# Scores of four heads in four row tiles, Q and K in one bank, and a last layer in output halves

**Trace summary.** One profiled execution on the slowest core, in us unless ns is written; L12 is line 12 of the kernel. 1 busy time (PEld: TensorE's weight loads), 2 busy tenths in 40 slices (PEclk: granted clock), 3 DMA queues, 4 the chain that ended last, 5 costly groups with the idle time before them and its releaser, 6 DMA issues.

```text
span 270.4 us, 4035 instructions; the slowest of 8 cores (267.2 to 270.4 us)
## 1 busy us (share of the span) xinstructions
PE 244.6 (90%) x1465; PEld 187.0 (69%) x1465; DVE 216.7 (80%) x330; ACT 145.2 (54%) x283; POOL 136.7 (51%) x81
## 2 busy tenths in 40 slices
PE   0279999999979999999999999999899999997991
PEld 0268988888867877887878778788656544575780
DVE  0789799999928698898999999999989940799421
ACT  1235471633187468685896758865775720570500
POOL 4142470892917719955880799399279600003000
PEclk9999999999997999999999999999999999999997
DMA  9678834032232320222034020120580440003522
GB/s 160 171 188 240 304 87 136 22 87 78 78 88 79 79 78 4 87 78 81 1 89 156 0 76 22 72 79 0 143 325 3 76 79 2 0 0 52 105 81 82
DMA packets 12120, 24.12 MB, mean 89 GB/s; under 512 B 6176, under 2 KB 6176, under 8 KB 12096
## 3 DMA queue, kind: packets, MB, share of 16 engines
q1 hardware_dynamic: 11456, 21.58, 26.0%
q0 software_dynamic: 640, 2.23, 5.7%
HBM read 22.75 MB, written 1.05 MB: 88 GB/s over the span
## 4 chain that ended last, share of the span: by engine, by line
PE 75%; DVE 12%; ACT 5%; issue 4%; DMA 2%; POOL 0%; DVEq 0%
PE k_ps L1110 18%; PE pt_ps L1146 6%; PE q_ps L1110 6%; PE second_ps L1130 5%; PE second_ps L1250 4%; PE pt_ps L1193 4%; PE second_ps L1193 4%; PE second_ps L1232 4%; PE tr_ps L1157 4%; PE first_ps L1127 3%; DVE ln_bn L780 2%; PE tr_ps L1173 2%; PE q_ps L1193 2%; PE first_ps L1193 2%; PE tr_ps L1193 2%
## 5 line engine op out<-in xcount | busy, mean ns | idle before, releaser
L545 POOL TENSOR_SCALAR look<-masks,lut_diff,lut 128x1024 f32<-128x1024 uint16 x41 | 91.8, 2252 | 24.8 <-DVE masks L870 23.6
L854 DVE COPY_PREDICATED ffn_w<-masks,look 128x1024 int32<-128x1024 uint16 x24 | 42.4, 1765 | 4.8 <-ACT ffn_w L636 4.0
L854 DVE COPY_PREDICATED look<-masks,look 128x1024 int32<-128x1024 uint16 x24 | 39.4, 1641 | 1.3
L654 ACT ACTIVATE probs<-probs,neg_max 128x256 f32<-128x256 f32 x64 | 38.6, 610 | 1.2 <-DVE neg_max L830 1.1
L662 ACT ACTIVATE turned_probs<-pt_ps 128x768 f32<-128x768 f32 x32 | 25.9, 809 | 17.9 <-PE pt_ps L1146 17.4
L1110 PE MATMUL k_ps<-xT_hi,w_hi 128*128 128x512 f32 (+1 forms) x72 | 29.4, 409 | 0.0
L545 POOL TENSOR_SCALAR ffn_w<-masks,lut_diff,lut 128x1024 f32<-128x1024 uint16 x5 | 10.3, 2057 | 34.4 <-DVE masks L870 34.4
L1146 PE MATMUL pt_ps<-ident,probs 128*128 128x128 f32 x192 | 26.3, 273 | 1.5 <-ACT turned_probs L662 1.5
L1110 PE MATMUL k_ps<-xT_hi,w_lo 128*128 128x512 f32 (+1 forms) x72 | 27.3, 380 | 0.0
L1110 PE MATMUL k_ps<-xT_lo,w_hi 128*128 128x512 f32 (+1 forms) x72 | 27.1, 377 | 0.0
L1146 PEld LDWEIGHTS pt_ps<-ident,probs 128*128 128x128 f32 x192 | 22.2, 141 | 5.6 <-issue 3.9
(11 more groups left out here) (208 smaller groups left out, 550.6 us busy)
## 6 DMA issues: line engine op xcount, KB each, us to landing
early<-w_chunks SPq DMA_DIRECT2D x16, 512.0 KB, 3.8
w_raw<-w_chunks SPq DMA_DIRECT2D x12, 512.0 KB, 3.6
ffn_w<-x SPq DMA_DIRECT2D x4, 512.0 KB, 5.8
late<-w_chunks SPq DMA_DIRECT2D x2, 512.0 KB, 6.3
last<-w_chunks SPq DMA_DIRECT2D x2, 512.0 KB, 9.1
late<-x SPq DMA_DIRECT2D x2, 512.0 KB, 9.8
late<-bo POOLq DMA_DIRECT2D x2, 512.0 KB, 6.2
late<-fbias POOLq DMA_DIRECT2D x2, 512.0 KB, 5.2
```

The costliest lines, as they stand in the source:

```text
L545: pool.tensor_scalar(look_buffer(o, j).bitcast(F32), low_bit, lut_diff[:, o, j:j + 1], lut[:, o, 2 * j:2 * j + 1], ALU.mult, ALU.add).then ...
L654: act.activation(row, row, ACT.Exp, scale=-1.0, bias=neg_max[s // 2 % 2][:, t, s % 2:s % 2 + 1], accum_out=sums[g % 2][:, t, h:h + 1]).the ...
L854: counted(dve.copy_predicated(look_buffer(o, dst), masks[:, plane], look_buffer(o, src)))
```

**Starting point.**

| | us |
|---|---|
| median of 3 runs | 271.52 |
| lowest, highest | 270.44, 271.53 |
| profiled execution | 272.18 |
| its span, slowest core | 270.4 (cores 267.2 to 270.4) |
| TensorE busy | 244.6 (90%) |
| VectorE busy | 216.7 (80%) |
| ScalarE busy | 145.2 (54%) |
| GpSimd busy | 136.7 (51%) |
| chain of waits, by engine | PE 75%, DVE 12%, ACT 5%, issue 4% |

**Computes.**

```python
def _L0_attn_ref(x, Wq, bq, Wk, bk, Wv, bv, Wo, bo):
    q = (x @ Wq.T + bq).reshape(b, l, h, hd).transpose(0, 2, 1, 3)
    ...
    scores = jnp.einsum('bhqd,bhkd->bhqk', q, k) / math.sqrt(hd)
    scores = jnp.where(causal, scores, -jnp.inf)
    att = jax.nn.softmax(scores, axis=-1)
    out = jnp.einsum('bhqk,bhkd->bhqd', att, v)
    return out.transpose(0, 2, 1, 3).reshape(b, l, d) @ Wo.T + bo

def _L0_ffn_ref(x, qweight, lut4, lut8, bias):
    mask = jnp.linalg.norm(x, axis=-1) > 64.0
    w_l = dequant_kbit(qweight, lut4, 4)
    w_h = dequant_kbit(qweight, lut8, 8)
    ...
    return jnp.where(mask[..., None], y_h, y_l) + bias

x = x + _L0_attn_ref(_layernorm(x), ...)
x = x + _L0_ffn_ref(_layernorm(x), ...)
```

**Modification.**

- Scores: for each group of four heads the four products of the first token tile (256 columns each) go to four row tiles and four banks in one go, and one slot later the four of the second tile (512 columns each). VectorE's maxima follow in the same order, four at a time. The probabilities have five rows of room in place of four.
- Q and K projections use one bank (k_ps) by turns, so each waits until ScalarE has copied the one before. The freed bank holds scores.
- Exponentials of head s + 1 are taken before ScalarE copies the turned probabilities of head s.
- Look-ups: 27 before the slots in place of 25, 5 in four slots in place of 7; 3 for each slot after the heads.
- Last layer: its weights are split in 16 pieces (an input chunk of 128 for one half of the outputs), those of the first half from slot 28 on; products run the first output half of both tiles, then the second, with the order of TensorE's pieces below. VectorE's eight first low parts stand ahead of the layernorm of the first tile.
- The squares for the norm and the order of stores follow.

```diff
-CHUNKS = F_CHUNK + KT
-PAIRS_LATE = RING + 4
+PIECES = 2 * KT
+PIECE_PAIRS = (0, 1, 2, 3, 5, 6, 4, 0)
...
-STEPS_FIRST = 4 * STEPS
+STEPS_FIRST = 4 * STEPS - STEPS_SLOT // 2
+ROWS = 5
...
-DQ_BEFORE = DQ_FIRST * DQ_OPS - 5
+DQ_BEFORE = DQ_FIRST * DQ_OPS - 3
 LOOKS_BEFORE_LOW = 5
-DQ_FOUR_SLOTS = 7
+DQ_FOUR_SLOTS = 5
+DQ_SLOT_LATE = 3
...
+def ffn_piece(n):
+
+    m = n - F_CHUNK
+    return (PIECE_PAIRS[m // 2], slice(m % 2 * 512, m % 2 * 512 + 512), m % KT,
+            slice(m // KT * OTILES // 2, (m // KT + 1) * OTILES // 2))
...
-    return min(DQ_BEFORE + DQ_FOUR_SLOTS * (s + 1) // 4, OTILES * DQ_OPS)
+    heads, rest = min(s + 1, HEADS), max(s + 1 - HEADS, 0)
+    return min(DQ_BEFORE + DQ_FOUR_SLOTS * heads // 4 + DQ_SLOT_LATE * rest, OTILES * DQ_OPS)
...
-        OUT_BANKS = (4, 5, 0, 1)
+        SCORE_BANKS = (0, 1, 6, 4)
+        OUT_BANKS = (5, 4, 0, 1)
...
-            return q_ps[:, 0:QN] if m == Q else k_ps[:, :]
+            return k_ps[:, 0:QN] if m == Q else k_ps[:, :]
...
+            def exponentials(s):
                 exponential(s, 0)
                 exponential(s, 1)
-            keep_projected(1, K)
+
+            exponentials(0)
             for s in range(SLOTS):
+                if s % GH != GH - 1 and s < HEADS:
+                    exponentials(s + 1)
...
-            def maximum(s):
-
-                if s == 0:
+            def maximum(g, t):
+
+                if g == 0:
                     dve.wait_ge(consts, 5)
                     dve.wait_ge(blocks_loaded, OWN * 16)
-                if s % 2 == 0 and s >= TURNED:
-
-                    for t in range(OWN):
-                        dve.wait_ge(exp_done[t], s - 2)
-                if s >= TURNED:
-                    dve.wait_ge(probs_turned, s - TURNED + 1)
-                for t, cols in enumerate((slice(0, QN), slice(QN, QN + SEQ))):
-                    dve.wait_ge(scores_done[t], s // 2 + 1 if t == 0 else s // 2 * 2 + 2)
-                    src = first_ps[:, s % 2 * QN:(s % 2 + 1) * QN] if t == 0 else banks[s % 2]
-                    dve.tensor_tensor_reduce(probs[:, s % TURNED, cols], src,
+                if g >= 2:
+
+                    dve.wait_ge(exp_done[t], (g - 1) * GH)
+                dve.wait_ge(scores_done[t], (g + 1) * GH)
+                cols = slice(0, QN) if t == 0 else slice(QN, QN + SEQ)
+                for h in range(GH):
+                    s = g * GH + h
+                    if s >= ROWS:
+                        dve.wait_ge(probs_turned, s - ROWS + 1)
+                    src = banks[SCORE_BANKS[h]]
+                    dve.tensor_tensor_reduce(probs[:, s % ROWS, cols], src[:, 0:QN] if t == 0 else src,
                                              hidden[:, :, :].rearrange("p t c -> p (t c)")[:, cols], -1.0, UNSEEN,
-                                             ALU.add, ALU.min, neg_max[s // 2 % 2][:, t, s % 2:s % 2 + 1])\
-                        .then_inc(max_done, 1)
+                                             ALU.add, ALU.min, neg_max[g % 2][:, t, h:h + 1])\
+                        .then_inc(max_done[t], 1)
...
+                for number, kind, index in fills_of_slot.get(s - 1, []):
                     if kind == "group":
                         dve.wait_ge(inv_spread, index + 1)
                         dve.tensor_tensor(attT[:, index, :], tr_ps[:, 0:QN], attT[:, index, :], ALU.mult)\
                             .then_inc(tr_free, 1)
+                if s < HEADS:
+                    look_up(min(dq_until(s - 1) + 1, dq_until(s)))
+                if s % GH >= 2 and s + GH < HEADS:
+                    maximum(s // GH + 1, s % GH - 2)
+                if s % GH == GH - 1 and s < HEADS:
+                    inverse(s // GH)
...
+            for n in range(F_CHUNK, F_CHUNK + KT):
+                split_lo(dve, n)
             x1_statistics(0)
             x1_normalize(0)
...
-                        if g == 1:
-
-                            pe.wait_ge(v_copied, m + 1)
-                        elif g > 1:
-
-                            pe.wait_ge(qk_kept, qk_count(g - 1, m))
+                        if n > 2:
+
+                            pe.wait_ge(qk_kept, n)
+                        elif n == 2:
+
+                            pe.wait_ge(v_copied, 1)
...
-            def scores(pair):
-
-                g, h = divmod(2 * pair, GH)
+            def scores(g, t):
+
                 pe.wait_ge(qk_kept, qk_count(g, K))
-                if pair == 0:
+                if t == 1:
+
+                    pe.wait_ge(max_done[0], (g + 1) * GH)
+                elif g == 0:
                     pe.wait_ge(v_copied, 5)
                 else:
 
-                    pe.wait_ge(max_done, 4 * pair)
-
-                def product(e, t):
-                    rows_of = slice((h + e) * HD, (h + e + 1) * HD)
+                    pe.wait_ge(max_done[1], g * GH)
+                for h in range(GH):
+                    rows_of = slice(h * HD, (h + 1) * HD)
                     qs, ks = qk[rows_of, g % 2, t * P:(t + 1) * P], qk[rows_of, g % 2, QN:QN + SEQ]
+                    bank = banks[SCORE_BANKS[h]]
                     if t == 0:
-                        return pe.matmul(first_ps[:, e * QN:(e + 1) * QN], qs,
-                                         ks.rearrange("r (t c) -> r t c", c=P)[:, 0:TILES:2, :],
-                                         start=True, stop=True)
-                    return pe.matmul(banks[e], qs, ks, start=True, stop=True)
-
-                product(0, 0).then_inc(strip_done, 1)
-                product(1, 1).then_inc(scores_done[1], 1)
-                product(0, 1).then_inc(scores_done[1], 1)
-                pe.wait_ge(strip_done, pair + 1)
-                product(1, 0).then_inc(scores_done[0], 1)
+                        bank = bank[:, 0:QN]
+                        ks = ks.rearrange("r (t c) -> r t c", c=P)[:, 0:TILES:2, :]
+                    pe.matmul(bank, qs, ks, start=True, stop=True).then_inc(scores_done[t], 1)
...
+            scores(0, 0)
+            project(3 * STEPS, 3 * STEPS + STEPS // 2)
+            scores(0, 1)
+            project(3 * STEPS + STEPS // 2, STEPS_FIRST)
...
+            for n in range(F_CHUNK, F_CHUNK + KT + 2):
+                token_layer(n, 0)
             turn_x1(1)
-            last_step(KT - 2, 0)
+            for n in range(F_CHUNK + KT + 2, F_CHUNK + KT + 6):
+                token_layer(n, 0)
             pe.wait_ge(x_lo_done, 2 * (TILES + OWN))
-            for kt in range(KT):
-                if kt == 4:
-                    last_step(KT - 1, 0)
-                last_step(kt, 1)
-                if kt == 3:
+            for n in range(F_CHUNK, F_CHUNK + KT):
+                token_layer(n, 1)
+            for n in range(F_CHUNK + KT + 6, F_CHUNK + PIECES):
+                token_layer(n, 0)
+            for n in range(F_CHUNK + KT, F_CHUNK + PIECES):
+                token_layer(n, 1)
+                if n == F_CHUNK + KT:
```

More of the change, by code:

```diff
@@ L252, in build @@
         w_lo += [xT_pairs[1], xT_pairs[3], w_parts[:, 1], w_stack[:, 1]]
-        neg_max = [sb(f"neg_max{i}", [P, OWN, 2]) for i in range(2)]
+        neg_max = [sb(f"neg_max{i}", [P, OWN, GH]) for i in range(2)]
         sums = [sb(f"sums{i}", [P, OWN, GH]) for i in range(2)]
@@ L280, in build @@
         y = [spent[:, t * D:(t + 1) * D] for t in range(OWN)]
-        squares = [spent[:, (OWN + t) * D:(OWN + t + 1) * D] for t in range(OWN)]
+        squares = [look[t][:, :].bitcast(F32) for t in range(OWN)]
         norm_sq = sb("norm_sq", [P, OWN])
@@ L286, in build @@
         flag = look[2][0:1, 36:37]
-        x1n = [look[t][:, :].bitcast(F32) for t in range(OWN)]
+        x1n = [spent[:, (OWN + t) * D:(OWN + t + 1) * D] for t in range(OWN)]
         def spans_last(columns):
@@ L384, in qk_parts_of_slot @@
         def qk_parts_of_slot(s):
-            return [(g, m) for g in range(2, GROUPS) for m in (Q, K)
-                    if slot_of_step((2 * g + m + 1) * STEPS - 1) + (2 if m == Q else 1) == s]
+            return [divmod(n, 2) for n in range(3, 2 * GROUPS) if 2 * n - 6 == s]
         def qk_count(g, m):
@@ L409, in split_lo @@
             eng.wait_ge(w_hi_done, n + 1)
[L410 to L415, removed]
+            if n < F_CHUNK:
+                hi, lo, raw = w_hi[pair_home(n)], w_lo[pair_home(n)], raw_chunk(n)
+            else:
+                pair, cols, kt, tables = ffn_piece(n)
+                hi, lo = (a[pair][:, cols].rearrange("p (o i) -> p o i", i=P) for a in (w_hi, w_lo))
+                raw = ffn_w[:, tables, kt, :]
+            eng.tensor_tensor(lo, raw, hi.bitcast(F32), ALU.subtract).then_inc(w_lo_done[by_vector(n)], 1)
         def look_buffer(o, i):
@@ L508, in _ @@
                     load_late((s - HEADS + 6) // 2)
-            for t in range(OWN):
-                for half in range(HALVES):
+            for half in range(HALVES):
+                for t in range(OWN):
                     cols = slice(half * 512, (half + 1) * 512)
```

(134 more changed lines are left out.)

33 lines of the change are left out of this document (14 added, 19 removed).

**Effect.** Run time went up by 1.7%.

The changed kernel takes 276.15 us (median of 4 runs, 275.75 to 276.43) against 271.52 us before; the ratio is 1.0166, with a 95% interval of 1.0129 to 1.0203. It is slower by 4.6 us, where 267.5 us (260.5 to 273.5) was forecast.

The account below looks back on a forecast made before the run. TensorE was taken to set the head stage's pace, with VectorE nearly full. 271.5 - 11 (heads) + 8.5 (tail) - 0.6 (last sum) gave about 268.4, lowered to 267.5 us for small waits; range 260.5 to 273.5.

Parts of the forecast that it names:

- The heads gain 11 us: Head stage: scores about 1.5 us less in each of eight groups, 12 us, less 1 to 2 us for the shared bank.
- Four row tiles did overlap: Scores: four heads' 256-column products together in about 0.45 us, 512-column ones in 0.9; 1.35 to 1.5 us against 2.98.
- the bank that Q and K share: Projections in the heads: each waits for ScalarE's copy, mostly covered by scores and transposes; 1 to 2 us lost.
- small waits in the heads: Head stage: exponentials taken a slot ahead remove small waits, moving the forecast from about 268.4 to 267.5 us.
- Five look-ups just let VectorE keep the pace: Head stage: VectorE can't keep TensorE's new pace with seven look-ups in four heads; with five, about 1.4 us each, it just does.
- The look-ups end 19 us after the last head: Tail: GpSimd's eight last-table entries take 15 us from about the last head's end, then three selections of 1.3; 3 us before.
- Low parts, layernorm and transposes then take 14 us: Tail after look-ups: eight half pieces, 5 us, and layernorm, 5.6 us; last layer starts about 33 us after heads, 23 before.
- The tail loses 8.5 us, less 0.6: Tail: last layer starts 10 us later against the heads, early splits and ordered halves return 1.5, one add fewer 0.6.
- The way to slower that was named, tiles that don't overlap beyond two: Scores: heads gain only their stalls while the tail loses 8 us, about 277 us; slower by over 0.5% had chance 0.18.

**Why the prediction was wrong.**

The forecast was 267.5 us, faster than the 271.5 of before; measured were 276.15 us, 4.6 us slower.

**The main cause.** The look-ups that build the second layer's weights form a serial path through VectorE and GpSimd to the second layer. The change cut them from seven to five in four head slots and left thirteen for after the heads. The last look-up ended at 231.6 us in place of 219.0, and TensorE stood idle 12.6 us for it. With six in four slots, and nothing else different, the kernel took 266.51 us, 9.6 us less; the look-ups ended at 219.3 us and the heads no later. With seven it took 274.0 us, as VectorE was full and the last head came at 220.3 us in place of 205.3. The cut of look-ups alone, made in the kernel before, took 289.74 us where that kernel took 272.0.

**The heads gain 11 us: right to within 1 us.** The last head's transposes started at 205.3 in place of 215.3 us, 10.0 sooner. Four row tiles did overlap: 1.65 us for four heads where 1.35 to 1.5 was forecast and 2.98 measured before, so 1.33 us in each of eight groups, 10.6 us where 12 was forecast. For the bank that Q and K share the profile shows 3.1 us of waits in all, where 1 to 2 was forecast. 10.6 less 3.1 is 7.5. Eight of the 56 weight transposes that TensorE made ahead of the last head now come behind it, about 0.9 us; where the rest of the 10.0 comes from no run separates. That the sum came out so near is in part luck. The forecast took another 0.9 us off for small waits in the heads; the 10.0 us are all that the heads gave, against 11.9.

**Five look-ups just let VectorE keep the pace: wrong, and this is the step that hid the result's cause.** With six look-ups it kept the pace too: the last head came at 205.5 us. With five it was busy only 15.7 and 16.4 us in two windows of 20, and it stood idle 24.1 us ahead of the score maxima over the kernel (6.5 before). Its look-ups up to that slot were done and the next scores were not there. The forecast counted VectorE's work but did not ask how much room was left. Its own numbers show the room: a group of four heads was to get 1.5 us shorter, and it took two look-ups of 1.4 us each out of it where one would nearly do.

**The look-ups end 19 us after the last head: mis-sized, measured 26.2.** This is the term that turned the sign. The forecast let the last table's entries start when the last head ends; they started 5.5 us later (210.8 against 205.3), since their masks come from VectorE, which first works through four earlier look-up steps (205.4 to 210.7 us). The eight entries took 16.7 us and not 15. The three selections behind them took 4.0, as forecast. 5.5 + 16.7 + 4.0 = 26.2. Without the 7.2 us that this is over the forecast, the sum below would give 3.0 us faster. With half of the eight entries written by ScalarE in place of GpSimd the look-ups ended 4 us sooner and the kernel took 274.64 us.

**Low parts, layernorm and transposes then take 14 us: right.** From the last look-up to the second layer were 13.2 us (231.6 to 244.7). The early low parts (VectorE's half of splitting the second layer's weights, ahead of the layernorm), charged with 5 us, could not be won back here by order alone: with the layernorm put ahead of them the second layer started no sooner (245.0 us), as TensorE reached its transposes only at 242 us, and the kernel took 282.35 us, with 4.3 us of waiting for the second tile's layernorm and a lower clock behind it. With TensorE's output pieces put ahead of the last table's transposes, it took 278.91 us. Each was tried alone, not both together.

**The tail loses 8.5 us, less 0.6: mis-sized.** The start of the second layer lost 16.2 us against the heads, where 10 was forecast. Its products and the last sum won 2.0, where 1.5 and 0.6 were. 16.2 - 2.0 = 14.2 lost where 7.9 was forecast; with 10.0 won in place of 11.9 that is +4.2 us in the profiled spans, where -4.0 was forecast. Of these 8.2 us the end of the look-ups has 7.2.

**The way to slower that was named, tiles that don't overlap beyond two, did not occur.** Its time of 277 us is near the measured one by luck. The loss came through the other half of the same sum.

**What to carry to other kernels.**

When two engines are both full in a stage, making one faster moves the time only by as much as the other's work can be moved with it, and the quota has to be tuned again: five, six and seven look-ups gave 276.2, 266.5 and 274.0 us. Work that is moved behind a stage is priced by its whole serial chain there, producers included, from when its first link can start. Look in the profile for idle time of an engine that has done its quota and waits for its next input: VectorE's 24.1 us ahead of the maxima showed that the quota of five was too small.

**What the runs showed of the hardware.**

- GpSimd's entry (128x1024, from uint16 to float32) took 1.19 us alone, at 226.34 us, and 2.2 us in the mean of the six before it (13.24 us), when VectorE's selections ran beside them. A selection took 1.3 us alone and 2.0 to 2.1 beside an entry, but 1.3 us where it began 0.10 to 0.15 us behind the start of an entry (at 210.96, 219.76 and 224.19 us); the entry then took 2.3. The Trainium skill, "SBUF — State Buffer", Who interferes with whom, says that a VectorE instruction with two SBUF inputs contends with a GpSimd instruction that reads SBUF. The trace agrees. So an entry and a selection side by side are each dearer, and the pair, 2.2 us, is little cheaper than one after the other (1.2 + 1.3).
- TensorE ran out of work at 219 us. Its granted clock was 1.00 (2.4 GHz) until 222 us, 0.63 in the window from 222 to 224, and 0.50 (1.2 GHz) in the windows from 224 to 237 us. There 12 matmuls of the output projection took 7.7 us on the chain, where their like took 5.15 before. That cost was hidden, as the layernorm ended only at 241.8 us. In the kernel with the output pieces put first it was not: the idle time lay right ahead of the transposes, which took 1.97 us in place of 1.04.
- With six look-ups four of the eight cores, the profiled one among them, had a granted clock of 0.81 from 239 to 255 us, though TensorE was busy all that time; the other four had 1.00. From the second layer's first product to the last sum the profiled core took 26.4 us, where the changed kernel's took 23.4 at 1.00. So the 266.5 us hold some 3 us of lower clock on that core. What lowered it no run here shows.
